# Row-block loops written out on three engines of a two-layer graph attention kernel

## The edit

On TensorE, ScalarE and VectorE the loops over row blocks become Python loops, so that every block has its own instructions with constants for addresses and semaphore values. A segment of one turn is written out too; the segment of two turns stays a loop, as do the loops over turns in block 0. ScalarE's loop of layer 1 is written out as well. GpSimd's and SyncE's loops stay. A scratch tile that marks waits gets 192 columns in place of 64, and a wait that hung on the block's number being a register now hangs on its being above zero.

```diff
-        carrier = sb("carrier", [P, 64])
+        carrier = sb("carrier", [P, 192])
...
+        def repeat(eng, lo, hi, turn):
+
+            if hi - lo == 1:
+                turn(lo)
+            else:
+                with eng.Fori(lo, hi) as q:
+                    turn(q)
...
-            with act.Fori(1, NB) as b:
+            for b in range(1, NB):
                 turn0(b, 0, after=lambda: sums(b, 0))
                 own_keys(b - 1, own_set)
                 for i, (lo, hi) in enumerate(SEGS):
-                    with act.Fori(lo, hi) as q:
-                        turn0(b, q)
+                    repeat(act, lo, hi, lambda q: turn0(b, q))
...
-            with act.Fori(1, NB - 1) as n:
+            for n in range(1, NB - 1):
                 sums(n, 1)
                 w_block(n + 1)
                 ep1(n)
...
-            with dve.Fori(1, NB) as b:
+            for b in range(1, NB):
                 turn0(b, 0)
                 no_keys0(b)
                 for i, (lo, hi) in enumerate(SEGS):
-                    with dve.Fori(lo, hi) as q:
-                        turn0(b, q)
+                    repeat(dve, lo, hi, lambda q: turn0(b, q))
...
                 dve.wait_ge(w_done, (b + 1) * K)
-                if not isinstance(b, int):
+                if not isinstance(b, int) or b > 0:
                     dve.wait_ge(p_made, b * NT + S1 // 2)
...
-            with dve.Fori(1, NB) as b:
+            for b in range(1, NB):
                 pack_w(b)
                 turn1(b, 0)
                 inverse_sums(b)
                 for i, (lo, hi) in enumerate(SEGS):
-                    with dve.Fori(lo, hi) as q:
-                        turn1(b, q)
+                    repeat(dve, lo, hi, lambda q: turn1(b, q))
...
-            with pe.Fori(1, NB) as b:
+            for b in range(1, NB):
                 turn0(b, 0, free=lambda i: pe.wait_ge(sums_out, 2 * b + (i - 1)))
                 for i, (lo, hi) in enumerate(SEGS):
-                    with pe.Fori(lo, hi) as q:
-                        turn0(b, q)
+                    repeat(pe, lo, hi, lambda q: turn0(b, q))
...
-            with pe.Fori(1, NB) as b:
+            for b in range(1, NB):
                 turn1(b, 0, free=lambda i: pe.wait_ge(sums_out, 2 * NB + 4 * b + (i - 3)))
                 for i, (lo, hi) in enumerate(SEGS):
-                    with pe.Fori(lo, hi) as q:
-                        turn1(b, q)
+                    repeat(pe, lo, hi, lambda q: turn1(b, q))
```

More of the change, by code:

```diff
@@ L286, in tile_columns @@
             return flat.rearrange("p (c n s) -> p c s n", c=TPB // 2, s=2)[:, t // 2, t % 2, :]
-        carriers = iter(range(64))
+        carriers = iter(range(192))
+        def repeat(eng, lo, hi, turn):
[4 more added lines that the diff above has]
+                    turn(q)
         def wait_here(eng, s, value):
```

## The program it belongs to

```python
def _L0_gnn_ref(x, adj, beta):
    norm2 = jnp.linalg.norm(x, axis=1, keepdims=True)
    cos = beta * (x @ x.T) / (norm2 @ norm2.T + EPS)
    masked = cos + (1.0 - adj) * NEG
    P = jax.nn.softmax(masked, axis=1)
    return P @ x
...
def _L1_gnn_ref(x, adj, ff0_w, ff1_w, attn_w, g1, b1, g2, b2):
    x_norm = _ln(x, g1, b1)
    mask = (adj > 0) | jnp.eye(n, dtype=bool)
    for i in range(K):                      # K = 2 heads
        h = x_norm @ ff0_w[i].T
        s_src = h @ attn_w[i, :c]
        s_dst = h @ attn_w[i, c:]
        e = jax.nn.leaky_relu(s_src[:, None] + s_dst[None, :])
        e = jnp.where(mask, e, jnp.float32(NEG))
        att = jax.nn.softmax(e, axis=1) @ h + x
        att = _ln(att, g2, b2)
        h_next = h_next + jax.nn.elu(att @ ff1_w[i].T) / K
    return h_next

h = jnp.maximum(_layernorm(x, axis=-1), 0.0)
x = x + _L0_gnn_ref(h, adj, L0_gnn_beta)
h = jnp.maximum(_layernorm(x, axis=-1), 0.0)
x = x + _L1_gnn_ref(h, adj, ...)
```

## Where the time went without the edit

| | before |
|---|---|
| median of 3 runs | 3391.68 us (3384.48 to 3399.99) |
| profiled execution, its own time | 3381.91 us |
| its span | 3379.9 us |
| TensorE busy | 3001.2 us (89%), 40715 matmuls |
| VectorE busy | 3030.3 us (90%) |
| ScalarE busy | 1339.3 us (40%) |
| instruction queue (q8) | 333 packets, 5.46 MB |
| instructions in the profile | 100886 |

### One profiled run, no edit

How to read it: one execution, slowest core, us unless ns; L and a number is a source line. 1 busy time by engine, 2 the same in 40 slices (tenths; PEclk the granted TensorE clock), 3 DMA queues, 4 the chain that set the end, 5 groups by cost and what they waited for, 6 DMA issues and landing times.

```text
span 3379.9 us, 100886 instructions
## 1 busy us (share of the span) xinstructions
PE 3001.2 (89%) x40715; PEld 2563.3 (76%) x40715; DVE 3030.3 (90%) x4100; ACT 1339.3 (40%) x1564; POOL 719.8 (21%) x611
## 2 busy tenths in 40 slices
PE   3999999999999999999689888998889988989887
PEld 3766666666666666666589888998888988989887
DVE  5898888888988888898799999999999999999997
ACT  6877777777777777777520000000000000000000
POOL 7032232222323321232101121011211212011220
PEclk8999999999999999999799999999999999999998
DMA  8677777778777667873122222221222212222220
GB/s 134 95 88 103 98 96 94 95 98 98 96 99 104 91 89 91 99 93 65 45 57 48 47 60 55 56 53 45 55 61 55 53 47 55 55 54 45 57 47 26
DMA packets 597723, 245.03 MB, mean 72 GB/s; under 512 B 545664, under 2 KB 558464, under 8 KB 597376
## 3 DMA queue, kind: packets, MB, share of 16 engines
q0 software_dynamic: 39424, 83.96, 22.7%
q1 hardware_dynamic: 538496, 138.71, 21.4%
q10 hardware_dynamic: 19456, 16.79, 1.9%
HBM read 293.87 MB, written 79.77 MB: 111 GB/s over the span
## 4 chain that ended last, share of the span: by engine, by line
PE 46%; DVE 34%; issue 15%; ACT 2%; POOL 2%; DVEq 0%; DMA 0%; SPq 0%; POOLq 0%; ACTq 0%
DVE p_sb L923 22%; PE acc L1066 15%; PE acc L1048 14%; PE acc L1034 13%; DVE p_sb L791 6%; DVE e_sb L801 3%; ACT e_sb L618 1%; DVE es L750 1%; PE aux L1115 1%; PE aux L1132 1%; DVE v_raw L947 1%; ACT oc L595 1%; DVE v L912 0%; DVE oc L811 0%; PE aux L1124 0%
## 5 line engine op out<-in xcount | busy, mean ns | idle before, releaser
L1066 PE MATMUL acc<-v,p_sb 128*128 128x129 f16 (+1 forms) x24576 | 1480.0, 222 | 196.1 <-DVE p_sb L923 117.6
L1066 PEld LDWEIGHTS acc<-v,p_sb 128*128 128x128 f16 x24576 | 1454.5, 114 | 219.9 <-DVE p_sb L923 122.6
L923 DVE SCALAR_TENSOR_TENSOR p_sb<-v_raw,xT_hi,m_sb 128x512 f32<-128x512 f32 x2048 | 1486.1, 802 | 76.4 <-PE acc L1066 72.9
L1048 PEld LDWEIGHTS acc<-v_raw,p_sb 128*128 128x128 f16 x12288 | 745.1, 98 | 205.5 <-issue 65.2
L801 DVE TENSOR_TENSOR e_sb<-e_sb,m_sb 128x1024 f32<-128x1024 f32 x512 | 673.1, 1315 | 197.7 <-ACT e_sb L618 183.3
L1048 PE MATMUL acc<-v_raw,p_sb 128*128 128x129 f16 (+1 forms) x12288 | 801.1, 221 | 52.3 <-DVE p_sb L791 51.9
L618 ACT ACTIVATE e_sb<-acc,beta_n,beta_s 128x1024 f32<-128x1024 f32 x512 | 617.3, 1206 | 306.9 <-PE acc L1034 279.5
L791 DVE TENSOR_TENSOR p_sb<-e_sb,p_sb 128x1024 f16<-128x1024 f32 x512 | 661.8, 1293 | 0.0
L626 ACT CAST p_sb<-e_sb 128x1024 f16<-128x1024 f32 x512 | 530.4, 1036 | 91.3 <-DVE e_sb L801 84.9
L1034 PE MATMUL acc<-xT_hi 128*128 (+1 forms) x1024 | 391.4, 382 | 44.3 <-issue 44.3
L1034 PE MATMUL acc<-xT_hi,xT_lo 128*128 (+1 forms) x1024 | 391.5, 382 | 0.0
(11 more groups left out here) (133 smaller groups left out, 1239.4 us busy)
## 6 DMA issues: line engine op xcount, KB each, us to landing
mask_scratch<-in_adj_dram POOLq DMA_DIRECT2D x64, 1024.0 KB, 15.6
v_raw<-src_scratch ACTq DMA_DIRECT2D x16, 512.0 KB, 3.6
v<-in_x_dram SPq DMA_DIRECT2D x8, 512.0 KB, 6.5
m_sb<-mask_scratch SPq DMA_TRANSPOSE x256, 4.2
xb<-in_x_dram ACTq DMA_DIRECT2D x16, 256.0 KB, 7.9
x_scratch<-xb POOLq DMA_DIRECT2D x16, 256.0 KB, 2.7
h_scratch<-hb POOLq DMA_DIRECT2D x16, 256.0 KB, 3.3
xb<-x_scratch POOLq DMA_DIRECT2D x16, 256.0 KB, 3.3
```

Of the source, the lines that this page charges most:

```text
L923: ins = dve.scalar_tensor_tensor(out=p_sb[:, u % PRING, k, :], in0=w_pair[:, k, :], scalar=c_pair[:, k, ds(jt, 1)], in1=mask_at(q, u), op0 ...
L1048: ins = pe.matmul(acc0(t), tile_columns(p_16[:, r, wh, s * BLK:(s + 1) * BLK], t), v0[:, ds((q * UNR + u) * (2 * VP) + vh * VP, VW)], star ...
L1066: ins = pe.matmul(acc1(k, t), p_half[:, u % PRING, k, :, 1 - wh] .rearrange("p (c n s) -> p c s n", c=TPB // 2, s=2)[:, t // 2, t % 2, :], ...
```

## Forecast, written ahead of the run

TensorE was taken to set layer 0's pace, VectorE, almost balanced and coupled with TensorE, to be layer 1's longer engine. Gains of 38 and 43 us sum to 81 us: 3392 - 81 = 3311 us, range 3275 to 3375.

## Measured

The kernel now needs 4.2% less time.

The kernel after takes 3249.17 us (median of 4 runs, 3248.94 to 3249.32), the kernel before 3388.82 us beside it (3384.48 to 3399.99): a ratio of 0.9583, 95% interval 0.9559 to 0.9607, so 139.7 us less. The forecast was 3311 us with a range of 3275 to 3375. The profiled execution after has a span of 3247.3 us, that of before 3379.9 us: the traces differ by 132.6 us, because the profiled execution of before was one of its quicker ones.

A forecast was written before the change was run, and what follows sets the result against it.

The forecast's parts named there:

- The return jump as the cause of the sequencer's waits: TensorE, both layers: waits of 41.6 us and 70.4 us read as the row-block loop's return, after which instructions are fetched anew.
- TensorE's small loops counted as nothing: Unrolled turns of length one lose their jumps too, but no large wait hangs on them, so no gain was counted.
- Straight-line code that runs dry: TensorE: 60 more fetches stall 2.5 us each, adding 150 us, for about 3460 us; slower was given 0.09.
- The prediction's strongest rival: Written-out code on TensorE stalls at 60 more fetches, giving about 3460 us; slower was given 0.09.
- the price of a jump in layer 0: TensorE, layer 0: about 45 us for 14 returns lies on the path, of which 38 us was kept as gain.
- The 7 us taken off: Layer 0: part of about 45 us expected back as TensorE's waits for VectorE, whose epilogue work is unchanged; 38 us kept.
- the mechanism: Layer 1: VectorE is the longer engine, so TensorE's stalls count only as VectorE idles: 3.4 us a block, 47 us.
- The discount: Layer 1: of 47 us of VectorE idle time over fourteen blocks, only 43 us was kept as gain.

## Afterwards

### Why the prediction was right in direction and too small

**The main cause.** TensorE's loop over row blocks had a long body, and each of its 14 return jumps in a layer cost a stall of the instruction sequencer, often followed by a stretch at half clock (1.2 GHz). With TensorE's loops alone written out, the kernel went from 3395.3 to 3261.9 us, 133.5 us less, where the whole change brought 139.7 us against 3388.8 us measured for the kernel before beside it; compared directly, 12.7 us lie between the two changed kernels. Keeping a loop, but with three blocks in its body and so 4 return jumps a layer in place of 14, took it to 3297.8 us: 97.5 us less, against 95.4 us by the count of jumps. Within that run, blocks of layer 0 took 92.2 to 92.6 us without a jump and 96.0 to 98.6 us with one.

**The return jump as the cause of the sequencer's waits: right.** The prediction read 41.6 us in 13 waits of layer 0 and 70.4 us in 28 waits of layer 1 as the return of the block loop. After the change no such wait is left at the matmuls. The loops that remain on TensorE, two turns in each block and seven in block 0, return too, over the body of one turn, and no issue wait stands at them: a jump back is cheap here when it is short. The Trainium skill, "Runtime: NRT & Kernel Launch", section "Instruction fetch mechanics", says that a taken branch to a target outside what the engine holds has to fetch before it goes on; the trace agrees, with a stall of 3.20 us at the long jump and none at the short ones. The packets of the instruction queue whose count changes with TensorE's code alone agree too: 333 with 14 long jumps a layer, 297 with 4, and 272 with none. That is 36 packets for 20 jumps and 61 for 28, about two refetched packets a jump, an estimate from these counts.

**TensorE's small loops counted as nothing: right once the long jump is gone.** The prediction counted nothing for the one-turn loops. In blocks without a return jump they cost nothing on TensorE: 92.58 us with them, 92.60 us without. Written out while the long jump stayed, they brought 27.0 us (3368.4 for 3395.3 us) with all 42 stalls of the two layers still there. Those runs had a higher granted clock, 0.971 to 0.976 on average for 0.961 to 0.968, so next to the jump the small loops have to do with how much half clock follows the stalls; why stays open.

**Straight-line code that runs dry: did not happen.** The prediction's strongest rival, 3460 us, had the written-out code stall TensorE at 60 new fetches. Its matmuls show no such wait, and its instruction queue moved 272 packets in place of 333.

**The step that failed: the price of a jump in layer 0.** The forecast took TensorE's idle time at the jumps, about 45 us, took off 7 us that it expected to come back as waits for VectorE, and kept 38 us; it had no term for the clock and none for the other engines' loops. In the traces, over 14 blocks layer 0 fell from 1358.8 to 1286.9 us, 71.8 us less. Three terms make this up:

- The stall with what follows from it at full clock: the six blocks before whose clock was 1.00 took a mean of 95.63 us, against a mean of 92.56 us with TensorE's part alone. That is 3.07 us a block, 43 us in 14. The stalls of these six blocks had a mean of 2.92 us, so the whole stall counted, with no discount.
- The clock, which the forecast left out. Eight of the 14 blocks had a stretch at 1.2 GHz behind the stall and took 98.12 us on average, 2.5 us more than the others: 20 us. Of the 2.5 us, 2.0 us are longer busy time of TensorE (91.45 for 89.43 us), some 16 us in all for the clock; about 0.4 us a block, the rest of the 20 us, is that these eight stalls were longer themselves (3.35 for 2.92 us). Two blocks with the same idle time of 3.20 us ran on at 1.00 and at 0.50 of the clock, and half clock also followed a stall of 2.76 us, while with ScalarE's and VectorE's loops alone written out one of 3.50 us was followed by the full clock; so the length of one stall does not tell whether the clock falls. After the change none of layer 0's blocks lost clock. The Trainium skill, "TensorE: Matmul & The Clock Gate", Part 1, has an idle TensorE drop from 2.4 to 1.2 GHz; the rows at 1.00 and 0.50 show these two levels.
- ScalarE's and VectorE's own loops: with them written out as well a block took a mean of 91.92 us in place of 92.56 us, 9 us in 14. The forecast had nothing for them. With only these two engines' loops written out the kernel gained 11.8 us (3383.6 for 3395.3 us).

The terms add up to 72 us. The 7 us taken off did not come: TensorE's waits for VectorE at layer 0's products fell, over the whole run, from 51.9 to 38.9 us. With TensorE's part alone they were 51.0 us, with ScalarE's and VectorE's parts alone 40.0 us. So freeing TensorE did not make it wait more, and the other engines' loops, once gone, made it wait less.

**Layer 1: the mechanism right, the size short.** The forecast priced TensorE's stalls by VectorE's idle time behind them, 3.4 us in one block, 47 us in all, of which it kept 43 us. Fourteen blocks fell from 1493.7 to 1434.6 us, 59.1 us or 4.2 us a block. VectorE's waits for TensorE fell from 72.4 to 21.0 us, that is by 51.4 us. What was left is the 1.4 us a block, 15 times, that the forecast had said would stay. VectorE's busy time fell a little too, from 101.20 to 100.80 us in the two blocks compared, which would make 5.6 us in 14 and most of the 7.7 us that are left of the 59.1 us. The discount had no ground, and the one block that the forecast read (3.4 us) lay below the mean of 51.4 / 14 = 3.7 us. The half clock acts here as well (a block's mean clock 0.97 before and 1.00 after; matmuls of 94 ns between the stalls for 58 ns after), but it was already inside the idle times that the forecast had read.

**What that made.** 38 us forecast and 71.8 us measured in layer 0, 43 and 59.1 us in layer 1: 81 us forecast and 130.9 us measured, on traces that differ by 132.6 us. Nearly all of the gain lies in these 28 blocks, where the forecast looked for it; the path was right, and its prices were too low.

### What to carry to other kernels

Where TensorE sets the pace, a stall of its sequencer costs its length and, when the clock falls behind it, up to as much again: here 3.1 us in blocks at full clock and up to 6.5 us in blocks with half clock. Compare the periods of blocks with a granted clock of 1.00 with those below it before pricing a stall; the trace of the kernel before already held both kinds. Look for loops whose body is many turns long; where writing them out wholly is too much, write several rounds into one turn: three blocks to a turn brought 97.5 of 133.5 us here with the loop kept. Short loops inside such a body can stay.

### What was not expected of the hardware

- The same sequencer stall of 3.20 us was followed by the full clock in one block and by half the clock in another. The kernel before spread over 22 us (3382.30 to 3404.75 in 14 runs), the kernel after over 0.4 us (3248.94 to 3249.32). The spread shrank with the stalls (3.7 us in the four runs with 4 jumps a layer), but the mean clock of a run does not order the times of the kernel before (3395.8 us at 0.968, 3391.9 us at 0.962), so what makes it stays open.
- Half clock also came without a stall of the sequencer. With TensorE's loops alone written out, seven blocks of layer 1 had a mean clock of 0.98; each time it fell at or just behind a wait of 1.95 to 1.98 us for VectorE at TensorE's start of a block. It cost next to nothing there, 102.61 to 102.66 us for 102.60 to 102.63 us, since VectorE sets the pace.
- A program with every block written out moved fewer instruction packets than the one with loops: 272 for 333 on the queue that carries TensorE's, though 58 for 14 on another.
- In layer 1 one return jump made two stalls, 2.78 us and then 2.20 us, with 21 matmuls between them.
